# Four edits to a 22-stage transformer kernel: first weight loads and splits, first statistics, the store, and the loop over the deep layers

**Profiler page.** One profiled execution on the slowest core, in us unless ns is written; L12 is line 12 of the kernel. 1 busy time (PEld: TensorE's weight loads), 2 busy tenths in 40 slices (PEclk: granted clock), 3 DMA queues, 4 the chain that ended last, 5 costly groups with the idle time before them and its releaser, 6 DMA issues.

```text
span 2845.7 us, 95474 instructions
## 1 busy us (share of the span) xinstructions
PE 2719.3 (96%) x33408; PEld 2529.7 (89%) x33408; DVE 2192.1 (77%) x5302; ACT 2138.0 (75%) x8462; POOL 1341.3 (47%) x1480
## 2 busy tenths in 40 slices
PE   6999998788889999999999999999999999999998
PEld 5999997677779999999999989999989999999998
DVE  6777776676677787868887878787878778888776
ACT  4888777666667788868888858887678788688885
POOL 3545465543444545465445445445344444454342
PEclk9999998887789999999999999999999999999999
DMA  4000000001010010000000000000000000000000
GB/s 114 0 4 3 0 2 12 0 1 38 0 27 13 0 31 1 19 9 9 22 9 1 20 17 0 23 9 19 9 10 22 9 1 19 17 1 1 2 0 16
DMA packets 39464, 36.37 MB, mean 13 GB/s; under 512 B 13008, under 2 KB 33744, under 8 KB 39088
## 3 DMA queue, kind: packets, MB, share of 16 engines
q1 hardware_dynamic: 39216, 33.14, 4.4%
HBM read 32.09 MB, written 1.05 MB: 12 GB/s over the span
## 4 chain that ended last, share of the span: by engine, by line
PE 85%; issue 6%; POOL 3%; DVE 3%; ACT 2%; DMA 1%; SPq 0%; DVEq 0%; POOLq 0%; ACTq 0%
PE score_ps L1073 13%; PE pT_both L1098 13%; PE pT_both L1044 9%; PE pT_both L1088 8%; PE pT_both L1046 8%; PE pT_both L1045 8%; PE pT_both L1112 6%; PE score_ps L1112 6%; PE pT_both L1333 3%; PE score_ps L1044 3%; PE score_ps L1045 3%; PE score_ps L1046 3%; POOL probs L452 2%; ACT probs L563 2%; PE pT_both L1040 1%
## 5 line engine op out<-in xcount | busy, mean ns | idle before, releaser
L452 POOL TENSOR_TENSOR probs<-probs,rinv 128x480 f32<-128x480 f32 (+1 forms) x896 | 895.3, 1016 | 1133.4 <-DVE rinv L790 1125.2
L563 ACT ACTIVATE probs<-score_ps,negmax 128x128 f32<-128x128 f32 (+1 forms) x3584 | 1243.0, 399 | 116.4 <-DVE negmax L785 110.6
L563 ACT ACTIVATION_READ_ACCUMULATOR probs<-score_ps,negmax 128x1 f32 x3584 | 871.6, 243 | 0.0
L785 DVE TENSOR_REDUCE negmax<-score_ps 128x4 f32<-128x480 f32 (+1 forms) x896 | 541.8, 666 | 249.2 <-PE score_ps L1073 248.8
L573 ACT ACTIVATE pT<-pT_both 128x1024 f32<-128x1024 f32 (+1 forms) x448 | 438.8, 1021 | 280.5 <-PE pT_both L1088 271.0
L1073 PE MATMUL score_ps<-qkT 64*128 64x120 f32 (+3 forms) x7168 | 468.2, 289 | 2.0 <-ACT qkT L550 1.6
L1073 PEld LDWEIGHTS score_ps<-qkT 64*128 64x128 f32 (+1 forms) x7168 | 433.7, 199 | 8.7 <-issue 4.5
L1098 PE MATMUL pT_both<-pT,v_sb 120*64 120x128 f32 (+3 forms) x7168 | 430.7, 288 | 2.1 <-ACT pT L573 2.1
L1098 PEld LDWEIGHTS pT_both<-pT,v_sb 120*64 120x64 f32 (+3 forms) x7168 | 368.6, 138 | 34.2 <-issue 4.6
L795 DVE TENSOR_SCALAR qkT<-pT_both 128x512 f32<-128x512 f32 (+1 forms) x526 | 352.4, 675 | 19.4 <-PE pT_both L1046 16.9
L1088 PE MATMUL pT_both<-ident,probs 64*120 64x64 f32 (+1 forms) x7168 | 280.9, 227 | 70.2 <-POOL probs L452 53.0
(11 more groups left out here) (79 smaller groups left out, 4864.5 us busy)
## 6 DMA issues: line engine op xcount, KB each, us to landing
w_raw<-L_xattn_w_qkv SPq DMA_DIRECT2D x12, 512.0 KB, 4.6
w_raw<-L_xattn_w_kv SPq DMA_DIRECT2D x8, 384.0 KB, 5.5
wo_sb<-L_xattn_w_sa_o SPq DMA_DIRECT2D x8, 256.0 KB
w_raw<-L_xattn_w_q SPq DMA_DIRECT2D x4, 512.0 KB, 3.8
wo_sb<-L_xattn_w_ca_o SPq DMA_DIRECT2D x8, 256.0 KB
obias<-out_biases SPq DMA_DIRECT2D x1, 1408.0 KB, 12.5
w_raw<-L_xattn_Wq SPq DMA_DIRECT2D x2, 512.0 KB, 4.3
wo_sb<-L_xattn_Wo SPq DMA_DIRECT2D x4, 256.0 KB
```

The lines of the kernel that those rows point to most:

```text
L452: nc.gpsimd.tensor_tensor(p, p, r, ALU.mult).then_inc(probs_ready, 1)
L563: e = nc.scalar.activation(probs[:, q % 4, h, 0:keys], score_ps[q % 4][:, h, 0:keys], ACT.Exp, bias=negmax[:, q % 4, h:h + 1], accum_out=s ...
L785: nc.vector.tensor_reduce(negmax[:, q % 4, :], score_ps[q % 4][:, :, 0:keys], AX.X, ALU.max, negate=True).then_inc(negmax_ready, 1)
```

**Timings so far.**

| what | us |
|---|---|
| median of 3 runs | 2846.5 (2831.75 to 2847.63) |
| the profiled execution's own time | 2847.46 |
| its span in the profile | 2845.7 |
| PE busy | 2719.3 (96% of the span) |
| DVE, ACT, POOL busy | 2192.1, 2138.0, 1341.3 |
| six weight parts split by DVE | from 9.59 to 15.97 |
| matrices of q, k, v of the first stage, 512 KB each, from issue to landing | 4.9, 5.8, 6.7 |
| first 256 KB of x, from issue to landing | 2.8 |
| last 1 MB store, from issue to landing | 5.1 |

**Computes.**

```python
x = _L0_xattn_ref(x, ctx_768, ...)   # self-attention, cross-attention, gated feed-forward
x = _L1_xattn_ref(x, ctx_768, ...)   # 16 heads of 8: self, feed-forward, cross, feed-forward
x = _L2_xattn_ref(x, ctx_768, ...)   # as L0
# _L3_xattn_ref
for i in range(DEPTH):               # DEPTH = 4, 16 heads of 64
    h = _ln(x, ln1_g[i], ln1_b[i])
    qkv = h @ w_qkv[i]
    q, k, v = jnp.split(qkv, 3, axis=-1)
    sa = _mha(_heads(q), _heads(k), _heads(v)) @ w_sa_o[i] + b_sa_o[i]
    x = sa + x
    h = _ln(x, ln2_g[i], ln2_b[i])
    q = h @ w_q[i]
    kv = context @ w_kv[i]
    k, v = jnp.split(kv, 2, axis=-1)
    ca = _mha(_heads(q), _heads(k), _heads(v)) @ w_ca_o[i] + b_ca_o[i]
    x = ca + x
    h = _ln(x, ln3_g[i], ln3_b[i])
    ff = jax.nn.gelu(h @ w_ff1[i] + b_ff1[i], approximate=False) @ w_ff2[i] + b_ff2[i]
    x = ff + x
```

**Modification.** The first stage's q and k come in halves of 512 columns, the first halves with a semaphore of their own (`first_w_loaded`). VectorE splits the four halves of q and k between its other first steps; GpSimd splits v. The statistics of groups 2 to 7 are taken at three points of the first group and no longer all behind it. The store is made in four parts (groups 0 to 3, 4 and 5, 6, 7), each after the addition that it needs. The loop over the first three deep layers becomes a Python loop, so that its body stands in the program three times. `next_attention` now tells the last layer by its number.

```diff
@@ -34,6 +34,7 @@
 ACT_QK, DVE_QK = 3, 5
 QKV_DMAS, WO_DMAS, FF_DMAS = 3, 2, 2
 W_PARTS = 6
+FIRST_V_PARTS = 2
 
 
 class Attention:
@@ -122,7 +123,7 @@
             run(stage, nxt)
 
     run_list(FRONT, deep_layer(0)[0])
-    with eng.Fori(0, DEPTH3 - 1) as layer:
+    for layer in range(DEPTH3 - 1):
         run_list(deep_layer(layer), deep_layer(layer + 1)[0])
     run_list(deep_layer(DEPTH3 - 1), None)
 
@@ -141,7 +142,7 @@
     if isinstance(nxt, Attention):
         return nxt
     if a.layer is not None:
-        return None if isinstance(a.layer, int) else Attention(a.stage + 2, a.number + 1, layer=a.layer + 1)
+        return None if a.layer == DEPTH3 - 1 else Attention(a.stage + 2, a.number + 1, layer=a.layer + 1)
     later = [s for s in FRONT if isinstance(s, Attention) and s.number == a.number + 1]
     return later[0] if later else deep_layer(0)[0]
 
@@ -264,7 +265,9 @@
         first_loaded = sem("first_loaded")
         x_loaded = sem("x_loaded")
         params_loaded = sem("params_loaded")
+        first_w_loaded = sem("first_w_loaded")
         w_loaded = sem("w_loaded")
+        first_v_hi = sem("first_v_hi")
         wo_loaded = [sem(f"wo{i}_loaded") for i in range(2)]
         wo_zeroed = sem("wo_zeroed")
         ff_loaded = sem("ff_loaded")
@@ -341,6 +344,15 @@
                     sp.dma_start(dst, w.rearrange("p (h e) -> p h e", e=width)).then_inc(w_loaded, 16)
                 return wo, width
 
+            def load_first(a):
+
+                q, k, v, wo = attn_w[a.number]
+                for lo, done in ((0, first_w_loaded), (512, w_loaded)):
+                    for n, w in enumerate((q, k)):
+                        sp.dma_start(w_raw[:, n, lo:lo + 512], w[:, lo:lo + 512]).then_inc(done, 16)
+                sp.dma_start(w_raw[:, 2, :], v).then_inc(w_loaded, 16)
+                return wo, SLOT
+
             def load_wo(a, wo, width, stages_done):
 
                 if not isinstance(stages_done, int) or stages_done > 0:
@@ -367,9 +379,11 @@
 
 
                 if isinstance(stage, Attention):
-                    wo, width = load_attention(stage)
                     if stage is FRONT[0]:
+                        wo, width = load_first(stage)
                         load_rest()
+                    else:
+                        wo, width = load_attention(stage)
                     load_wo(stage, wo, width, wo_free_after(stage))
                 else:
                     load_ff(stage, ff_free_after(stage))
@@ -392,9 +406,12 @@
                 sp.dma_start(obias[:, :, :], out_biases.partition_broadcast(128)).then_inc(params_loaded, 16)
 
             run_network(sp, load)
-            sp.wait_ge(y_taken, B * STAGES + 1)
-            sp.dma_start(out.rearrange("b s d -> s b d"), xs[:, :, :]).then_inc(stored, 16)
-            sp.wait_ge(stored, 16)
+            tokens_out = out.rearrange("b s d -> s b d")
+            parts = ((0, 4 * GB), (4 * GB, 6 * GB), (6 * GB, 7 * GB), (7 * GB, B))
+            for lo, hi in parts:
+                sp.wait_ge(y_taken, B * (STAGES - 1) + hi + 1)
+                sp.dma_start(tokens_out[:, lo:hi, :], xs[:, lo:hi, :]).then_inc(stored, 16)
+            sp.wait_ge(stored, 16 * len(parts))
 
 
         @block.gpsimd
@@ -475,7 +492,7 @@
                 hi = part(w_hi[:, a.slot, bass.ds(matrix, 1), cols])
                 lo = part(w_lo[:, a.slot, bass.ds(matrix, 1), cols])
                 nc.gpsimd.tensor_copy(hi, raw).then_inc(w_hi_ready, 1)
-                pool.wait_ge(w_hi_ready, a.number * W_PARTS + matrix * 2 + half + 1)
+                pool.wait_ge(w_hi_ready, a.number * W_PARTS - FIRST_V_PARTS + matrix * 2 + half + 1)
                 nc.gpsimd.tensor_tensor(lo, raw, hi, ALU.subtract).then_inc(w_split, 1)
 
             def attention(a, nxt):
@@ -529,6 +546,13 @@
                     inverse_deviation(f.stage + 1, NG // 2 - 1)
 
             inverse_deviation(0, 0)
+            pool.wait_ge(w_loaded, 16 * QKV_DMAS)
+            for part in range(FIRST_V_PARTS):
+                cols = slice(part * 512, part * 512 + 512)
+                nc.gpsimd.tensor_copy(w_hi[:, 0, 2, cols], w_raw[:, 2, cols]).then_inc(first_v_hi, 1)
+                pool.wait_ge(first_v_hi, part + 1)
+                nc.gpsimd.tensor_tensor(w_lo[:, 0, 2, cols], w_raw[:, 2, cols], w_hi[:, 0, 2, cols], ALU.subtract)\
+                    .then_inc(w_split, 1)
             pool.wait_ge(params_loaded, 48)
             add_output_bias(0, 0, 0)
             add_output_bias(0, 1, 1)
@@ -686,21 +710,14 @@
                 row_moments(n, count)
                 return keep_moments(b, n, count)
 
-            def split_part(a, matrix, half):
-
-                hold(dve, w_loaded, (a.number + 1) * (16 * QKV_DMAS), dve_held)
-                n = a.number * W_PARTS + matrix * 2 + half
+            def split_first(matrix, half):
+
+                n = half * 2 + matrix
                 cols = slice(half * 512, half * 512 + 512)
-
-                def part(t):
-                    return t.rearrange("p a n -> p (a n)")
-
-                raw = part(w_raw[:, bass.ds(matrix, 1), cols])
-                hi = part(w_hi[:, a.slot, bass.ds(matrix, 1), cols])
-                lo = part(w_lo[:, a.slot, bass.ds(matrix, 1), cols])
-                nc.vector.tensor_copy(hi, raw).then_inc(w_hi_ready, 1)
+                nc.vector.tensor_copy(w_hi[:, 0, matrix, cols], w_raw[:, matrix, cols]).then_inc(w_hi_ready, 1)
                 dve.wait_ge(w_hi_ready, n + 1)
-                nc.vector.tensor_tensor(lo, raw, hi, ALU.subtract).then_inc(w_split, 1)
+                nc.vector.tensor_tensor(w_lo[:, 0, matrix, cols], w_raw[:, matrix, cols], w_hi[:, 0, matrix, cols],
+                                        ALU.subtract).then_inc(w_split, 1)
 
             def split_w1(f):
                 wide = (2 if f.gated else 1) * FF
@@ -829,7 +846,11 @@
                 qk(2)
                 if stats is not None:
                     stats(NG - 2)
+                if between is not None:
+                    between((2, 3))
                 qk(4)
+                if between is not None:
+                    between((4,))
                 row_max(Q, 0, a.keys)
                 row_max(Q + 1, 1, a.keys)
                 qk(5)
@@ -857,7 +878,7 @@
                 if stats is not None:
                     stats(NG - 1)
                 if between is not None:
-                    between()
+                    between((5, 6, 7))
 
             def attention(a, nxt):
                 def group(g, par, pair, last_pair, last):
@@ -1006,17 +1027,21 @@
             for b in range(0, 2 * GB, GB):
                 statistics(b, b, GB).then_inc(stats_ready, 1)
             first = FRONT[0]
-            for part in range(W_PARTS):
-                split_part(first, part // 2, part % 2)
+            dve.wait_ge(first_w_loaded, 32)
+            split_first(0, 0)
             normalise_rows(0, 0, 0)
+            split_first(1, 0)
             take_hT(0, 0, 0)
+            dve.wait_ge(w_loaded, 16 * QKV_DMAS)
+            split_first(0, 1)
+            split_first(1, 1)
             normalise_rows(0, 1, 0)
-
-            def statistics_of_rest():
-
-                dve.wait_ge(x_loaded, 16)
-                for b in range(2 * GB, B, GB):
-                    statistics(b, b, GB).then_inc(stats_ready, 1)
+            dve.wait_ge(x_loaded, 16)
+
+            def statistics_of_rest(groups):
+
+                for g in groups:
+                    statistics(g * GB, g * GB, GB).then_inc(stats_ready, 1)
 
             take_first_group(first, between=statistics_of_rest)
             dve.wait_ge(params_loaded, 48)
@@ -1128,7 +1153,8 @@
                     pe.wait_ge(dve_qk_ready, dve_before + a.qk_count(c, True))
 
                 pe.wait_ge(hT_ready, a.stage * NG + 1)
-                pe.wait_ge(w_split, (a.number + 1) * W_PARTS)
+                if f is not None:
+                    pe.wait_ge(w_split, (a.number + 1) * W_PARTS)
                 qk(0)
                 if f is not None:
                     pe.wait_ge(y_taken, f.stage * B + B - 2 * GB + 1)
@@ -1156,6 +1182,8 @@
                     dve_done(4)
                     qk(7)
                     dve_done(5)
+                    if f is None:
+                        pe.wait_ge(w_split, W_PARTS)
                     project_v(a, 0, 0, av_ps[1])
                     act_done(7)
                     dve_done(6)
```

**Outcome.** Run time went down by 0.98%.

| | before | changed |
|---|---|---|
| median, us (7 runs each) | 2846.35 (2831.75 to 2848.17) | 2816.64 (2808.03 to 2822.43) |
| span of the profiled execution, us | 2845.7 | 2814.9 |
| TensorE's granted clock over the span | 0.968 | 0.975 |

The ratio is 0.9902 with a 95% interval of 0.9883 to 0.992. The kernel became faster by 1.0%; the line at 1% lies inside the interval.

A forecast was written before the change was run, and what follows sets the result against it. TensorE, busy 96% of the span, was taken to bound the deep layers, and loads, VectorE and the store the ends. Terms 13 + 7.5 + 2.5 + 2.7, about 26 us less, gave 2820 us, range 2807 to 2834.

The forecast's parts named there:

- Each jump back of the loop costs about 6.5 us, two of them 13.: Deep layers: writing the layer loop out removes TensorE's 5.5 us waits and the lower clock after them, 13 us in all.
- The strongest way to a slower kernel: Written-out layers: first-time code fetch costs 5.5 us in each of six added stages, 33 us lost, time 2854 us.
- The first projection starts near 11 us, 7.5 less.: Start: first weight halves land near 6.5 us, so the first projection starts near 11 instead of 18.80, 7.5 us less.
- Spreading the statistics gives 2.5 us.: First group: half of the six statistics' 6.6 us moves into VectorE's gaps, about 2.5 us less what they delay there.
- The last part of the store lands in about 2.8 us, 2.7 less at the end.: End: the store's last part has an eighth of the bytes, estimated 2.8 us as for x's first 256 KB.
- The sum, 26 us to 2820.: Whole kernel: loop 13, first projection 7.5, statistics 2.5 and store 2.7 give about 26 us less, 2820 us.

**Why the prediction was right, and where its terms were off.**

The main cause of the gain is the layer loop. With its loop written out and nothing else changed the kernel before took 2832.6 us in place of 2845.1, nearly half of what the whole change brought. With all of the change but that, it took 2830.4 us. Of the rest, 9.7 us were gained at the start, where weights come and are split in halves and the statistics are spread, and 3.3 us at the end by the store in parts, as the profiles show it. No run changed the halves alone or the store alone.

**Each jump back of the loop costs about 6.5 us, two of them 13.** Right. The forecast compared the stretch between two cross-attentions across a jump, 395.4 us, with the one across the exit of the loop, 388.9. In the changed kernel both stretches across a former jump are 388.1 and 388.4 us, 13.7 us less together; with the loop alone written out the time fell by 12.5. The forecast named TensorE's wait of 5.5 us and a lower clock behind it. Both are there: TensorE is busy for 2.1 us less in each of these stretches, and before, it had worked at 0.58 of its full clock for some 6 us behind the wait (1677 to 1683 us). What the forecast did not see is the second engine. With the loop written out on TensorE alone the kernel took 2839.0 us and got only half of the gain, since VectorE stands 3.4 us behind its own jump; with both written out it took 2830.6 against 2843.7 and got all. The two stands run side by side: the kernel pays for the longer, and taking away TensorE's alone uncovers VectorE's.

That an engine stands still there because it has to get the loop's head again agrees with the Trainium skill, Runtime: NRT & Kernel Launch, section Instruction fetch mechanics: a taken branch whose target is out of the engine's small window of instructions has to fetch it before going on. The trace agrees in so far as the waits of 5.5 us end in "issue", come only at the two jumps and vanish engine by engine as the jump does; no run here watched the fetch itself.

**The strongest way to a slower kernel was that new code costs a wait in each added stage, 33 us.** It did not happen: TensorE's waits that end in "issue" are 5.0 us in 6 waits over the whole changed kernel, none above 1.4. Code that is run in order, once, cost nothing that can be seen here, although twelve deep stages now stand in the program where six did.

**The first projection starts near 11 us, 7.5 less.** Mis-sized: it starts at 11.95, 6.85 less (and 18.80 less 11 is 7.8; the sum took 7.5). The landing of the first halves (6.46) and the order of the steps were as forecast. What was left out is GpSimd's split of v at the same time: the subtraction for `h_lo` took 1.44 us in place of the 0.43 that it took in the kernel before. With GpSimd held back until VectorE's splits were done it took 0.42 us again, and the first projection started at 10.99. The Trainium skill, SBUF — State Buffer, section Who interferes with whom, says that a VectorE instruction with two inputs in on-chip memory contends with a GpSimd instruction that reads it, and that copies and casts can too. The trace agrees: subtractions of 0.69 took 1.65 us and casts of 0.42 took 0.83 beside GpSimd's.

**Spreading the statistics gives 2.5 us.** Too small: with them all behind the first group again, the rest of the changed kernel came 3.3 to 3.7 us later, by single executions. Half of them did leave the end of the group (3.3 us). They delayed what stands ahead by more than the forecast took off (2.0 us by the second group's `h_lo`, against 0.8). What it didn't count is that TensorE's wait shrinks from 4.6 to 0.9 us and its clock no longer drops (0.74 over 6 us with the statistics behind, 1.00 spread). For the start as a whole the errors cancel, which is luck: 10 forecast, 9.7 measured up to the load of `wo` for the third attention stage, at 225 us before and 215 after.

**The last part of the store lands in about 2.8 us, 2.7 less at the end.** Right in kind, a little too small: from the last addition to the end pass 2.7 us in all, 3.3 less. The two 128 KB parts took 1.8 us from issue to landing (median of the two), where the 256 KB of x, from which the estimate was taken, took 2.8:

```profile
out<-xs SPq DMA_DIRECT2D x2, 128.0 KB, 1.8
```

**The sum, 26 us to 2820.** Measured were 2816.6 us, 29.7 less than the median before, or 27.9 by the ratio. The parts of the profiled span that answer to the forecast's terms are 13.7, 9.7 and 3.3, together 26.7 us. The remaining 4.1 us of the 30.8 us lie almost wholly in the front stages, between 225 and 783 us, where nothing was changed: 558.1 before, 553.6 after. They can't be put down to the change. The same stretch took 557.5 to 558.0 us in four of the six kernels made for the experiments, two with the new start among them, 553.7 in the one that keeps the loop, and 551.7 in one whose start and front are those of the kernel before. So it differs between executions of the same code. The difference is in the clock: TensorE is busy there for 5.4 us less with as many matmuls. In one window of 15 us at the same place of the program, with TensorE busy for 13.36 us in both, the granted clock was 0.90 in the kernel before and 1.00 in the changed one, and 108 and 116 matmuls are recorded in it (390 to 405 and 380.4 to 395.4 us). Whether the new start makes the shorter kind more frequent stays open; one profile of each kernel can't tell.

**What to carry to other kernels.**

As here, a long loop on several engines can cost a fixed stand at each jump back, and engines pay it side by side: when it is written out on one engine, look again at the same place for a wait on the next, whose own stand need not show in the timeline as long as the first one's covers it. Compare stretches of equal work with and without the jump rather than adding up waits, as this gave the loop's price to within 5%. When work is moved to an idle engine beside VectorE, count what it does to the instructions on the critical path at that moment, and when it is moved off a wait of TensorE, count the clock that comes back (here from 0.74 to 1.00 over 6 us).

**What the runs showed of the hardware that was not expected.**

- TensorE stood 5.51 us behind its loop's jump, and VectorE 3.37 us behind its own in the kernel whose TensorE had no jump. The stand of VectorE showed only once TensorE's was gone.
- Two splits side by side on VectorE and GpSimd slowed mostly VectorE: its three instructions went from 1.53 to 3.92 us, while GpSimd's subtraction stayed at 1.26 to 1.34 us (1.28 alone) and one of its casts went from 0.61 to 0.81.
- In four executions with the same first loads VectorE could begin its first split at 6.46, 6.48, 7.69 and 7.88 us: the loads alone move the start by over a microsecond. The times of one kernel move by more than that: those of the kernel before ran from 2829.4 us, with a mean granted clock of 0.976, to 2848.5, with 0.968.
